# Third and fourth load of low features ahead of a pair's stores, and the guard of the lengths kept as a column beside the squares

**Profiler page.** How to read it: one execution, slowest core, us unless ns; L and a number is a source line. 1 busy time by engine, 2 the same in 40 slices (tenths; PEclk the granted TensorE clock), 3 DMA queues, 4 the chain that set the end, 5 groups by cost and what they waited for, 6 DMA issues and landing times.

```text
span 3850.6 us, 47573 instructions
## 1 busy us (share of the span) xinstructions
PE 3524.7 (92%) x16974; PEld 2601.4 (68%) x16983; DVE 2507.5 (65%) x4023; ACT 2038.1 (53%) x3331; POOL 2475.6 (64%) x2583
## 2 busy tenths in 40 slices
PE   5937999999999999999999999999999999999999
PEld 3426777777746777777756777777755777777754
DVE  8985777777786777777787777777777333333321
ACT  4735655555644555555546455555545455555550
POOL 2047877777747777777747777777756577777750
PEclk9967999999999999999999999999999999999999
DMA  7042222222354222222245322222225222222222
GB/s 285 1 142 99 96 102 99 99 99 99 113 169 158 91 83 83 82 83 83 72 155 187 117 85 87 84 87 85 73 95 190 99 83 83 83 82 84 81 84 92
DMA packets 163307, 399.55 MB, mean 104 GB/s; under 512 B 11848, under 2 KB 83584, under 8 KB 153216
## 3 DMA queue, kind: packets, MB, share of 16 engines
q1 hardware_dynamic: 163072, 396.52, 29.1%
HBM read 302.10 MB, written 94.37 MB: 103 GB/s over the span
## 4 chain that ended last, share of the span: by engine, by line
PE 68%; DVE 12%; POOL 8%; ACT 4%; DMA 4%; issue 2%; SPq 1%; POOLq 0%; DVEq 0%; ACTq 0%
PE pax L1467 24%; PE pst L1524 10%; PE ppv L1544 10%; PE pst L1440 6%; DVE mx L1225 5%; PE pax L1504 5%; PE ppv L1550 4%; DMA xl<-xl_scr 3%; PE pax L1485 2%; PE pst L1304 2%; POOL rs L619 1%; POOL xlo L555 1%; POOL pl L531 1%; PE ppv L1467 1%; DVE scn L1180 1%
## 5 line engine op out<-in xcount | busy, mean ns | idle before, releaser
L531 POOL TENSOR_TENSOR pl<-pf,ph 128x1024 fp32r<-128x1024 f32 x512 | 1218.7, 2388 | 272.2 <-ACT pf L865 271.4
L1006 DVE TENSOR_SCALAR_CACHE_REDUCE trash<-keys,state 128x2048 uint8<-128x2048 f32 x384 | 899.6, 2343 | 10.6 <-DVE state L1018 0.6
L1225 DVE TENSOR_REDUCE mx<-pax 128x1 f32<-128x512 f32 x960 | 617.8, 686 | 242.6 <-PE pax L1504 239.3
L859 ACT ACTIVATE ph<-pst 128x1024 fp32r<-128x1024 f32 x512 | 525.1, 1026 | 427.2 <-PE ppv L1550 359.7
L1208 DVE TENSOR_REDUCE ss<-sq 128x4 f32<-128x256 f32 x256 | 107.2, 419 | 651.9 <-ACT sq L826 651.9
L865 ACT ACTIVATE pf<-pst 128x1024 f32<-128x1024 f32 x512 | 523.4, 1022 | 0.4 <-DMA out_x<-pf 0.4
L619 POOL TENSOR_TENSOR rs<-rs,half 128x4 f32<-128x4 f32 x256 | 264.3, 1032 | 309.5 <-DVE rs L1211 306.1
L1467 PE MATMUL pax<-wh,xl 128*128 128x384 f32 x1792 | 375.1, 355 | 60.3 <-DMA xl<-xl_scr 60.3
L1504 PE MATMUL pax<-sA 65*128 65x512 f32 x960 | 371.0, 444 | 56.5 <-DVE mx L1225 34.7
L1467 PE MATMUL pax<-wh,xh 128*128 128x384 f32 x1920 | 388.7, 346 | 25.7 <-DVE vl L1218 19.3
L1467 PE MATMUL pax<-wl,xh 128*128 128x384 f32 x1920 | 384.4, 339 | 0.0
(11 more groups left out here) (196 smaller groups left out, 5513.1 us busy)
## 6 DMA issues: line engine op xcount, KB each, us to landing
xl<-xl_scr SPq DMA_DIRECT2D x224, 512.0 KB, 3.4
wh<-w_scr SPq DMA_DIRECT2D x24, 1536.0 KB, 6.4
wl<-w_scr SPq DMA_DIRECT2D x24, 1536.0 KB, 9.8
keys<-in_x SPq DMA_DIRECT2D x32, 512.0 KB, 5.6
xl_scr<-xlo SPq DMA_DIRECT2D x64, 256.0 KB, 3.4
wo<-wo_scr SPq DMA_DIRECT2D x4, 4096.0 KB, 13.9
pf<-out_x SPq DMA_DIRECT2D x64, 256.0 KB, 3.7
out_x<-pf SPq DMA_DIRECT2D x64, 256.0 KB, 3.1
```

The source lines that it names most:

```text
L531: e.tensor_tensor(pl[:, w % 3, :], pf[:, w % 3, :], ph[:, w % 3, :].bitcast(F32), ALU.subtract).then_inc(t_lo, 1)
L859: e.activation(ph[:, w % 3, :], src, ACT.Exp, scale=DH ** -0.5).then_inc(t_eh, 1)
L1006: e.tensor_scalar(trash[:], kv, thr_f, None, ALU.is_ge, ALU.add, accum_out=cnt[:, c:c + 1]).then_inc(z_cnt, 1)
L1225: e.tensor_reduce(mx2[:, j // T, j % T, c:c + 1], max_banks(alone, j)[:, c, :], axis=AX, op=ALU.max).then_inc(m_mx, 1)
```

**Old kernel.**

- median of 3 runs (lowest, highest): 3857.1 us (3850.4, 3864.59)
- profiled execution: its own time, span of the trace: 3852.56 us, 3850.6 us
- granted TensorE clock, mean over the span: 0.968
- busy: PE, PEld: 3524.7 us (92%), 2601.4 us (68%)
- busy: DVE, ACT, POOL: 2507.5 us (65%), 2038.1 us (53%), 2475.6 us (64%)
- chain that ended last: PE, DVE, POOL, ACT, DMA: 68%, 12%, 8%, 4%, 4%
- sums of squares (L1208), mean plus EPS (L1211): 256 each, medians 419 ns and 170 ns

**Task.**

```python
def _rms_norm(x, g):
    return x * rsqrt(mean(x * x, axis=-1, keepdims=True) + 1e-6) * g

# x: (4, 1024, 1024), 16 heads of 64
# 1: a top-k mask (k = 10240) over softmax(x) scaled by s and cond, added to x
adj = (s * cond) * softmax(x) / sqrt(1024)          # diagonal excluded
x = x + top_k_mask(adj, 10240)
# 2: conditioned attention
scale, shift = split(cond @ W_emb + b_emb)
xn = _rms_norm(x, g_norm) * (1 + scale) + shift
q, k, v = split_heads(xn @ W_qkv)
q, k = _rms_norm(q, g_q), _rms_norm(k, g_k)         # over the 64 entries of a head
o = softmax(q @ k.T * 64 ** -0.5) @ v
x = x + o + o @ W_out
```

**Change tried.** In SyncE's program of a pair, the load of tile 2 is issued ahead of the store of the first half of the heads, and the load of tile 3 ahead of the store of the second half. The waits of each load and each store stay as they are. Apart from this, the squares' tile gets one more column per head, the 65th, that holds EPS from the setup on, the square is taken of the input times 64 ** -0.5, so that the sum over 65 columns is the mean plus EPS, and VectorE's second instruction per tile (L1211) and its semaphore are gone; GpSimd's power reads the sums. The Square now writes four rows of 64 at a stride of 65.

```diff
-    sq = sb("sq", [P, 4, DH])
+    sq = sb("sq", [P, 4, DH + 1])
...
-            if not first:
-                for h in range(2):
+            for h in range(2):
+                if prep:
+                    self.load_xl(gp + 1, 2 + h)
+                if not first:
                     e.wait_ge(t_oe, 2 * (gp - 1) + h + 1)
                     e.dma_start(oT_pairs[:, i - 1, h * HALF:(h + 1) * HALF],
                                 ostg[:, h * HALF:(h + 1) * HALF]).then_inc(d_ost, 16)
             if prep:
-                for t in range(2, T):
+                for t in range(4, T):
                     self.load_xl(gp + 1, t)
...
+            e.memset(sq[:, :, DH:DH + 1], EPS).then_inc(c_eps, 1)
...
-            wait_apart(e, a_ms, u + 1, passed)
-            e.tensor_tensor(rs[:, cols], rs[:, cols], half4[:], ALU.pow).then_inc(a_rs, 1)
+            wait_apart(e, a_ss, u + 1, passed)
+            e.tensor_tensor(rs[:, cols], ss[:, cols], half4[:], ALU.pow).then_inc(a_rs, 1)
...
-            e.activation(sq[:].rearrange("p h d -> p (h d)"), bank[:, 0:4 * DH], ACT.Square).then_inc(a_sq, 1)
+            e.activation(sq[:, :, 0:DH], bank[:, 0:4 * DH].rearrange("p (h d) -> p h d", h=4), ACT.Square,
+                         scale=DH ** -0.5).then_inc(a_sq, 1)
...
         def prep_sums(self, gp, t):
             e, u = self.e, T * gp + t
-            cols = slice(4 * (t % 2), 4 * (t % 2) + 4)
             e.wait_ge(a_sq, u + 1)
-            e.tensor_reduce(ss[:, cols], sq[:], axis=AX, op=ALU.add).then_inc(a_ss, 1)
-            wait(e, a_rs, 3 * u - 4)
-            e.wait_ge(a_ss, u + 1)
-            e.tensor_scalar(rs[:, cols], ss[:, cols], 1.0 / DH, EPS, ALU.mult, ALU.add).then_inc(a_ms, 1)
+            if u == 0:
+                e.wait_ge(c_eps, 1)
+            wait(e, a_rs, 3 * u - 5)
+            e.tensor_reduce(ss[:, 4 * (t % 2):4 * (t % 2) + 4], sq[:], axis=AX, op=ALU.add).then_inc(a_ss, 1)
```

More of the change, by code:

```diff
@@ L99, in cond_block @@
     prefix, cand, thr = state[:, 0:1], state[:, 1:2], state[:, 2:3]
-    bit, flip, acc = (sb(n, [P, 1], I32) for n in ("bit", "flip", "acc"))
+    bit, acc = (sb(n, [P, 1], I32) for n in ("bit", "acc"))
     ahead = sb("ahead", [P, 2, 3], I32)
@@ L229, in cond_block @@
                          "a_zero", "a_g", "a_qk"))
-    a_ms = sem("a_ms")
     m_s, m_mx, m_cb, m_row, m_ev = (sem(n) for n in ("m_s", "m_mx", "m_cb", "m_row", "m_ev"))
@@ L243, in cond_block @@
     w_h, w_l, f_lo, c_one, a_vs = (sem(n) for n in ("w_h", "w_l", "f_lo", "c_one", "a_vs"))
+    c_eps = sem("c_eps")
     d_wst, d_w2, d_wos, c_tri = sem("d_wst"), sem("d_w2"), sem("d_wos"), sem("c_tri")
```

**Forecast.** The prediction took the kernel to be bound by TensorE inside the pairs, except for one stop per pair for tile 2's low features. It summed 3857 - 60 - 39 - 5 = 3753 us, range 3735 to 3785 us.

**Outcome.** New time over old: 0.9703, so faster.

| | before | after |
|---|---|---|
| median (lowest, highest), 4 runs each | 3857.85 us (3850.4, 3864.59) | 3741.46 us (3737.57, 3752.27) |
| profiled execution: its own time, span | 3852.56, 3850.6 us | 3742.5, 3740.6 us |
| mean granted clock; span times (1 - clock) | 0.968; 123 us | 0.979; 79 us |
| busy PE | 3524.7 us | 3482.5 us |
| chain that ended last, DMA's share | 4% | 1% |

The ratio is 0.9703, with a 95% interval of 0.9676 to 0.973: about 115 us faster. The two traces differ by 110.0 us in span, of which 42.2 us are TensorE's busy time, for the same matmuls, and 67.8 us its idle time.

The account below looks back on a forecast made before the run.

Parts of the forecast that it names:

- The stops vanish whole, -60 us: TensorE's third matmul group of tile 2, waiting for low features: all 24 stops of 2.5 us go, -60 us.
- The clock behind each stop, -39 us: TensorE after each stop runs at clock 0.50, mainly the next eight matmuls; 1.6 us saved in 24 pairs, -39 us.
- The lost VectorE instruction, -5 us: Chain to stage gets shorter; of TensorE's 43 stops (29.2 us), at most about 0.2 us each saved: -5 us, little sure.
- The strided Square and the 65th column, nothing: ScalarE's Square and the sum over one more column cost nothing, as ScalarE and VectorE idle in every tile.
- The way to a slower kernel: Between tiles, VectorE and GpSimd used the stop to catch up; TensorE then waits for them: 3880 us; slower by over 0.5%: 0.02.

**Why the time came out at 3741 us, and which term was off.**

**The cause.** In 24 pairs TensorE stood still for 2.5 us because the load of tile 2's low features was behind two stores in SyncE's queue, and the second of them waited for ScalarE to write the heads. The trace before has 60.3 us of such stops, the one after none. Most of these stops also lowered the clock behind them, about 39 us more. With the order of loads and stores alone changed the kernel took 3755.6 us, about 103 us of the 115 us gained; with that order put back and the rest of the change kept, 3854.0 us. It is the third load (tile 2's) that counts: with it alone ahead of the stores the time was 3742.1 us, the same as with both.

**The stops vanish whole, -60 us: right.** The prediction said so because tile 0, whose slot the load needs, is projected long before the heads are written. After the change the load went out 11.36 us ahead of the second store, and the wait for the low features is absent.

**The clock behind each stop, -39 us: right as a sum, by luck in its parts.** The granted clock fell to 0.50, 1.2 GHz, behind 20 of these 24 stops. With the order alone changed TensorE was busy 39.4 us less for the same work (3524.7 against 3485.3 us), and no stretch at 0.50 is left in those pairs. The prediction put 1.5 us a pair on the eight matmuls behind the stop, as 2.92 us less 1.40 us. But 1.40 us is the time of eight in the middle of a row; eight that start out of a stop take 1.66 us at a clock of 1.00, and behind four stops the clock didn't fall at all. All matmuls with low features together lost 22.8 us, about 1 us a pair, and the remaining 17 us or so were lost by what followed them, for which the prediction had 0.1 us a pair. The two errors cancelled (and 24 times its 1.6 us is 38.4 us, which it rounded up to 39).

That the idle stop is the cause, and not the place in the program, was shown by filling it: with 30 needless matmuls in each stop and the load as late as ever the clock stayed up and the kernel got 29 us faster, 19 us of overrun included. With 22 it got 37 us faster, though 12 stops of 0.65 us in the mean were left; behind one of these, of 1.50 us, the clock fell. The Trainium skill ("TensorE: Matmul & The Clock Gate", section "HAM oscillation — how this bites in real kernels") describes waits for a DMA, mostly longer than the ones here, after which the clock is at half rate each time; the trace agrees for 20 of 24 stops, with 0.50 behind them.

**The lost VectorE instruction, -5 us: the mis-sized term.** On top of the new order the 65th column, which makes VectorE's mean plus EPS unnecessary, measured 11.4 us between the traces, and 14 us between the medians (3755.6 against 3741.5 us). The prediction had estimated at most 0.2 us for each of the 43 waits for `stage`, GpSimd's result, and booked 5 us. That wait fell by 7.5 us (29.1 to 21.6 us), or 0.17 us over the 43: the estimate for the most was right, the discount from it was not. 27 of the 43 waits vanished. TensorE's busy time fell by 2.8 us more. The prediction also left out that this instruction stood ahead of `vl`, the low part of v, for which TensorE waited 19.2 us in 23 stops. All of that wait ended, but 17.5 us more of waits for ScalarE's write of the heads (`ostg`, 18.2 us, up from 0.7 us) appeared one step later, so only 1.7 us of it were gained: the second condition was met 0.75 us after TensorE came to it, almost when the first had been, and took over. These three parts make 12.0 us. With the old order the column alone was worth only about 6 us.

**The strided Square and the 65th column, nothing: right.** The Square took 380 ns before and 381 ns after, the sum of squares 419 and 423 ns.

**The way to a slower kernel did not happen.** VectorE and GpSimd were thought to use the stop to catch up. TensorE's waits for VectorE's row maxima (34.7 and 34.8 us) and for GpSimd's low part of the exponentials (5.1 and 5.1 us) are unchanged.

The sum was 104 us, 3753 us; the measured 3741 us is 12 us below. About half of that is the third term, 11.4 us where 5 us were booked. The rest is the scatter of runs: the sum was taken from the median of 3857 us, while its rows come from a run of 3852.6 us, and the traced run after lies 1 us above its median. Between the two traces the terms of 60, 39 and 5 us meet 98.6 us for the order and 11.4 us for the column.

**What to carry to other kernels.**

In a queue that issues in order, look at what stands ahead of the issue that somebody waits for: the load that was late had its own condition met many microseconds earlier, and one load moved ahead of two stores was worth nearly 3%, 103 us of 3858 us. Price an idle stop of TensorE at more than its length, by reading the granted clock and the same matmuls' duration behind it; here 60 us of stops cost another 39 us. Compare with matmuls that also start out of a stop (1.66 us for eight), not with those in the middle of a row (1.40 us), and look at all stops and at what follows the first matmuls, since the clock fell behind 20 of 24 and more than a third of the loss came later. When a wait is to be removed, look for the next condition of the same instruction or of the one behind it, since only the difference between the two is gained.

**What was not expected of the hardware.**

Stops of 2.5 us in the mean, 3.4 us at most, brought the clock to 1.2 GHz in 20 of 24 pairs, though TensorE was busy through nearly all the rest of the pair; in the pair shown it had only one more stop near, of 0.82 us, for `vl`, which ended some 3 us before the long one began. That short stop does not do it alone: with only the order changed it stayed (23 times), and the clock fell in none of those pairs. After the change the 24 stops for `ostg` (0.75 us, once 1.0 us) lowered the clock in none either (1.00 from 450 to 1000 us). With 22 small matmuls in each stop the clock fell once, behind a rest of 1.50 us, and not behind rests of 0.8 us and less. Whether a stop of 2.5 us would do it without the short one ahead was not tried.

A small VectorE instruction, the mean plus EPS of the kernel before, took up to fourteen times its median of 170 ns beside GpSimd. In the timeline (start us, us, engine and line), and in the groups of instructions (the mean is the last number before the idle time):

```profile
1556.31 4.73 POOL L531 TENSOR_TENSOR pl<-pf,ph 128x1024 fp32r<-128x1024 f32 x2
...
1558.69 2.37 DVE L1211 TENSOR_SCALAR rs<-ss 128x4 f32<-128x4 f32 x1
1560.98 0.28 DVE L1218 TENSOR_TENSOR vl<-pax,vh 128x128 fp32r<-128x128 f32 x1
```

```profile
L1211 DVE TENSOR_SCALAR rs<-ss 128x4 f32<-128x4 f32 x256 | 105.7, 413 | 27.0
```

The instruction of 4 columns ended when GpSimd's second `pl` did (1561.06 and 1561.04 us). Of the 256 instructions 27 took over 1 us, 2.40 us at most, and each of the 27 ended within 0.04 us of the end of one `pl` instruction of GpSimd; together they make 58 of the 62 us by which the mean (413 ns) exceeds the median over all 256. The sum of squares just ahead of it and `vl` just behind it show nothing of the kind (419 and 283 ns in the mean). The Trainium skill ("SBUF — State Buffer", section "SBUF: two separate sides") describes a port pair that VectorE in its two-port modes and GpSimd share, and that the one which starts first holds for its whole instruction; the common ends agree with it, but no run here varied the mode or the data's place, so the mechanism stays argued. What was measured is that without the instruction this hold-up of `vl` is gone.
